# Slot attention and experts kernel: the later round's normed payload from a shift on VectorE and activations on ScalarE

## The chip, the cores and the metric

The kernel runs on one core of a Trainium2 chip. Times are device microseconds (us) of one launch; the figure compared is the median of the runs. The engines are TensorE (PE, with its weight loads PEld), VectorE (DVE), ScalarE (ACT), GpSimd (POOL) and SyncE (SP). Each has one program that it works through in order, and they wait for each other by semaphores.

## The reference, cut to what matters

```
x = x + slot_attention(layernorm(x), ctx)      # 3 rounds of attention and a GRU cell, per batch
x = x + moe(layernorm(x))

def layernorm(x): return (x - mean) / sqrt(var + 1e-5)

def moe(xt):                                    # 4096 tokens of 128 values, 8 experts, 2 per token
    logits = xt @ Wg
    idx1, idx2 = the two largest of logits
    xe[idx, pos] = xt                           # each pair's row, by expert
    ye = gelu(xe @ W1 + b1) @ W2 + b2
    return w1 * ye[idx1, pos1] + w2 * ye[idx2, pos2]
```

There are 32 batches of 128 tokens. The change concerns the second layernorm, whose result is the payload that goes to the experts.

## The kernel before

Four batches make a group; there are eight groups. Group g is worked by lane g % 4 in round g // 4, so round 0 holds groups 0 to 3 and the later round 1 holds groups 4 to 7. A tile named with a lane's number (`pay30`, `rstd23`, `shift3`) is lane 3's. A table gives each step its slot relative to its group's start (`BEFORE`, `UNIT`, `AFTER`), and each engine's program goes slot by slot and, within one, through a row of `if "step" in now` in an order written by hand. Slots order an engine's own queue only; across engines the semaphores count.

After its last GRU step a group goes through the steps of `AFTER`. `turn_h` (PE) transposes the state back. `add_x` (DVE) adds x, giving `x2`. `measure_2` (DVE) takes mean and variance plus epsilon into `moments2` and `rstd2`. `root_2` (POOL) raises `rstd2` to the power of minus one half, in place. `norm_2` writes the normed tokens to `pay`. `turn_2`, `copy_2` and `logits` (PE, ACT, PE) give the expert logits, and `choose` (DVE) the two experts of each token. `count` (PE) and `place` (DVE) give each pair its slot in the experts' buffer, `slot_u`. `pay` (POOL) writes the row numbers and copies the payload for the second choice. Then POOL scatters: eight indirect DMAs a group, one for each choice and batch, in `send_pairs`. The table `SENDS` says which of the 64 is issued in which slot: in slot 29 four ahead of POOL's other steps and ten behind them, in slot 30 three behind, in slot 31 four ahead and 14 behind.

In round 0 `norm_2` is on ACT: DVE forms `shift` = -mean * rstd2 (`shift_of_2`), and ACT computes rstd2 * x2 + shift, one activation a batch. In the later round DVE does all of it in `normed`, four `tensor_scalar` that subtract the mean and multiply. Groups 4 to 7 have this `norm_21` in slots 27 to 30, near the end of DVE's slot.

The experts' work is cut into tiles of 256 rows. Eight early tiles (0 to 7) take rows of the first four groups, 23 more take the rest in a last phase. In slot 30 each engine calls `begin_tiles(0)`, which starts tiles 0 to 2; `tile_step(0)` comes in slot 30 and `tile_step(1)` in slot 31, the others behind the last slot. For a tile SP loads the rows, PE transposes them (`turn_rows`, L627), ACT takes their high part (`split_rows`, L874, `h_hi`) and DVE the low part (`low_rows`, L1286, `h_lo`). DVE splits the first layer's weights in the same way (`split_w1`, L1267 to L1270, `u_hi` and `u_lo`; L1262 loads registers for it). PE does the first layer (L641 to L643), ACT the gelu (L885), PE the second layer (L656), DVE adds the bias (L1303), and POOL scatters the results (L1617), those of the early tiles too only behind all its token scatters. The last phase begins with tile 8, whose rows are loaded when every token scatter has landed.

On DVE in slot 30 the order is: `add_x` and `measure_2` of group 7, `begin_tiles(0)`, `choose` of group 6, `norm_2` of group 7, `tile_step(0)`, `place` of group 6.

Of the kernel before, what the change touches and what calls it, by code (L numbers as in the profile page):

```python
# [17 lines left out]
def xattn_moe_kernel(nc, x, ctx, proj, gru, columns, Wg, W1, b1, W2, b2, out):  # L18
# [16 lines left out]

    B, S, D = x.shape
    E, _, F = W1.shape
    TOP = 2
    T = B * S
    CAP = 2 * TOP * T // E  # L40
    NTOK = T // P
    GB = 4
# [30 lines left out]
    with ExitStack() as stack:  # L73
        def sb(name, shape, dt=F32):
            return stack.enter_context(nc.sbuf_tensor(name, shape, dt))
# [7 lines left out]
        def lane_sems(name):  # L83
            return [sem(f"{name}{l}") for l in range(LANES)]
# [55 lines left out]
        shift = [sb(f"shift{l}", [P, GB]) for l in range(LANES)]  # L140
# [5 lines left out]
        logits = sb("logits", [P, NTOK, E])  # L146
# [74 lines left out]
        s_pay, s_scat = lane_sems("payload_ready"), lane_sems("payload_scattered")  # L221
# [41 lines left out]
        def nth(l, n):  # L263

            return LANES * n + l + 1
# [5 lines left out]
        def h_of(l, n):  # L271

            return h_first[l] if n == ITERS else hT[l]

        def wait_h(eng, l, n):
# [3 lines left out]
            else:  # L279
# [17 lines left out]
        AFTER = [{"turn_h": 0, "add_x": 0, "measure_2": 1, "root_2": 2, "shift": 3, "norm_2": 3, "pay": 3,  # L297
                "turn_2": 3, "copy_2": 3, "logits": 3, "choose": 3, "count": 4, "place": 4},
                 {"turn_h": -1, "add_x": 0, "measure_2": 0, "root_2": 0, "norm_2": 0, "pay": 1, "turn_2": 1,
                "copy_2": 1, "logits": 1, "choose": 1, "count": 2, "place": 1}]  # L300

        plan = {}

# [51 lines left out]
        def at_slot(slot):  # L355

            return {step: lrn for (t, step), lrn in plan.items() if t == slot}
# [402 lines left out]
        def _(act):  # L760
# [6 lines left out]
            def copy_x(l, r, _):  # L767
                act.wait_ge(s_xT, nth(l, r))
                act.activation(h_of(l, ITERS * r)[:, :, :], (lane_bank[l] if r else bank_hn)[:, :], ACT.Copy).then_inc(s_h0, 1)
# [8 lines left out]
            def copy_v(l, r, _):  # L778
                act.wait_ge(s_v, nth(l, r))
                if r:  # L780
                    act.wait_ge(s_u, nth(l, ITERS * r - 1))
                act.activation(v[l][:, :, 0:D], lane_bank[l][:, :].rearrange("p (b d) -> p b d", b=GB), ACT.Copy)\
                    .then_inc(s_ve, 1)
# [12 lines left out]
            def square(l, _, n):  # L796
                wait_h(act, l, n)
                act.activation(work[l][:, :, :], hT[l][:, :, :], ACT.Square).then_inc(s_sq, 1)
# [19 lines left out]
            def tanh_z(l, _, n):  # L818
                act.wait_ge(s_Z, nth(l, n))
                act.activation(tz[l][:, :, :], bank_z[:, :], ACT.Tanh, bias=bias_rz[:, 1:2], scale=0.5).then_inc(s_tz, 1)  # L820
# [27 lines left out]

            def norm_2(l, r, _):
                act.wait_ge(s_fsh, nth(l, r))  # L850
                for b in range(GB):
                    last = act.activation(pay[l][0][:, b, 0:D], x2[:, GB * (LANES * r + l) + b, :], ACT.Identity,
                                          bias=shift[l][:, b:b + 1], scale=rstd2[l][:, b:b + 1])
                last.then_inc(s_fln, 1)
# [53 lines left out]
            for slot in range(SLOTS):  # L908
                now = at_slot(slot)
                if "square" in now:  # L910
                    square(*now["square"])
                if "tanh_z" in now:
                    tanh_z(*now["tanh_z"])
                if "copy_v0" in now:
                    copy_v(*now["copy_v0"])
                if "share" in now:
                    share(*now["share"])
                if "high_h" in now:
                    high_h(*now["high_h"])
                if "norm_20" in now:  # L920
                    norm_2(*now["norm_20"])
                if "square_c0" in now:
                    square_context(*now["square_c0"])
                if "copy_c0" in now:
                    copy_context(*now["copy_c0"])
                if "copy_kq0" in now:
                    copy_kq(*now["copy_kq0"])
                if "copy_x0" in now:
                    copy_x(*now["copy_x0"])
                if "square_c1" in now:  # L930
                    square_context(*now["square_c1"])
                if "tanh_n" in now:
                    tanh_n(*now["tanh_n"])
                if "tanh_r" in now:
                    tanh_r(*now["tanh_r"])
                if "copy_kq1" in now:
                    copy_kq(*now["copy_kq1"])
                if "copy_hn" in now:
                    copy_hn(*now["copy_hn"])
                if "copy_21" in now:  # L940
                    copy_2(*now["copy_21"])
                if "copy_20" in now:
                    copy_2(*now["copy_20"])
                if "copy_c1" in now:
                    copy_context(*now["copy_c1"])
                if "copy_v1" in now:
                    copy_v(*now["copy_v1"])
                clear(slot)
                if "high_u" in now:
                    high_u(*now["high_u"])  # L950
                if "copy_x1" in now:
                    copy_x(*now["copy_x1"])
                for j in STEPS.get(slot, [])[1:]:
                    tile_step(j)
                if slot == FIRST_SLOT:
                    begin_tiles(0)
                if "exp" in now:
                    exp(*now["exp"])
                for j in STEPS.get(slot, [])[:1]:
                    tile_step(j)  # L960
# [11 lines left out]
        def _(dve):  # L972
# [83 lines left out]
            def norm_2(l, r, _):  # L1056
                dve.wait_ge(s_frs, nth(l, r))
                dve.wait_ge(s_scat[l], 16 * TOP * GB * r)
                normed(LANES * r + l, pay[l][0], moments2[l], rstd2[l], s_fln)

            def shift_of_2(l, r, _):
                dve.wait_ge(s_frs, nth(l, r))
                dve.scalar_tensor_tensor(shift[l][:, :], moments2[l][:, :, 0], -1.0, rstd2[l][:, :], ALU.mult, ALU.mult)\
                    .then_inc(s_fsh, 1)
# [60 lines left out]
            def update(l, _, n):  # L1125
                dve.wait_ge(s_zh, nth(l, n))
                if n == ITERS:
                    dve.wait_ge(s_hf, nth(l, 0))
                dve.scalar_tensor_tensor(hT[l][:, :, :], hn[l][:, :, :], 0.5, tr[l][:, :, :], ALU.mult, ALU.add)\
                    .then_inc(s_h, 1)  # L1130
# [251 lines left out]
            for slot in range(SLOTS):  # L1382
                now = at_slot(slot)
# [41 lines left out]
                    times_z(*now["times_z"])  # L1425
                if "update" in now:
                    update(*now["update"])
                if slot == PLAN_SLOTS[0]:
                    count_tiles(0)
                if slot == PLAN_SLOTS[1]:  # L1430
# [16 lines left out]
                    gru_parts()  # L1447
                if "choose1" in now:
                    choose_experts(*now["choose1"])
                if "norm_21" in now:  # L1450
                    norm_2(*now["norm_21"])
                for j in STEPS.get(slot, [])[:1]:
                    tile_step(j)
                if "place1" in now:
# [203 lines left out]
```

## Time and profile before

| | us |
|---|---|
| median of 3 runs | 445.77 |
| lowest and highest | 445.48, 446.48 |
| the profiled execution's own time | 447.92 |
| span in its trace | 446.2 |
| busy: PE, DVE | 377.3, 345.8 |
| busy: POOL, ACT | 280.3, 262.8 |

The profile is of one execution. Its own time lies 2.15 us above the median and 1.72 above its span. Times in the trace count from the start of the span. The busy times are sums over stages that have different limits, so they don't tell which engine sets the end; the chain and the timelines do.

### The profile page before, as it was taken

The page shows a single profiled execution, that of the slowest core. Times are in us where ns is not written, and L with a number is a line of the kernel's source. Part 1 is how long each engine was busy: PE and PEld are TensorE (multiplying, and loading weights), DVE is VectorE, ACT ScalarE, POOL GpSimd, SP SyncE. Part 2 cuts the span into 40 slices and gives each one's busy share as a digit, 9 for nine tenths or more (in the row PEclk, how much of TensorE's full clock was granted, in tenths as well). Part 3 has the DMA queues.
Part 4 walks back from the last instruction along what each step waited for, and adds up shares of the span by engine and source line. Part 5 has one row for each costly group of instructions (what it writes and reads, how often), then busy time and mean ns, then how long its engine had stood idle before and what let it go on. Part 6 is the DMA issues. An engine that isn't in the chain of part 4 may idle for free.

```text
span 446.2 us, 8791 instructions
## 1 busy us (share of the span) xinstructions
PE 377.3 (85%) x2624; PEld 334.8 (75%) x2624; DVE 345.8 (77%) x1151; ACT 262.8 (59%) x721; POOL 280.3 (63%) x301
## 2 busy tenths in 40 slices
PE   2869989999999988989997748896799999998960
PEld 1548777878888877778886638885699899998960
DVE  5676887678889888888878996885477776789755
ACT  3647767767677886777876315441457555553520
POOL 4733567874734547777884888777777465545560
PEclk9999999999999998999999965999699999999995
DMA  8999968600000000000000013221322222652624
GB/s 238 318 355 358 348 253 270 238 1 0 2 2 0 2 0 25 19 19 24 30 27 0 30 36 102 74 59 55 113 85 84 66 79 88 181 149 61 187 80 141
DMA packets 43487, 46.88 MB, mean 105 GB/s; under 512 B 5270, under 2 KB 30873, under 8 KB 43440
## 3 DMA queue, kind: packets, MB, share of 16 engines
q1 hardware_dynamic: 30576, 20.98, 16.8%
q10 hardware_dynamic: 8320, 16.91, 10.5%
q0 software_dynamic: 4544, 8.44, 5.7%
q8 instruction: 21, 0.34, 0.3%
q14 instruction: 26, 0.21, 0.2%
HBM read 18.87 MB, written 28.34 MB: 106 GB/s over the span
## 4 chain that ended last, share of the span: by engine, by line
PE 59%; DVE 19%; POOL 9%; issue 7%; DMA 4%; ACT 1%; SPq 1%; DVEq 0%; POOLq 0%
PE bank_xn L656 13%; POOL expert_in L1541 5%; PE lane_bank L468 5%; PE lane_bank L521 4%; PE lane_bank L541 3%; PE bank_hn L627 2%; PE bank_z L641 2%; PE bank_r L641 2%; PE bank_r L642 2%; PE bank_r L643 2%; PE bank_z L642 2%; PE bank_z L643 2%; DVE stats L1010 2%; PE bank_r L473 2%; PE lane_bank L512 2%
## 5 line engine op out<-in xcount | busy, mean ns | idle before, releaser
L1617 POOL DMA_INDIRECT expert_rows<-results,dest x62 | 62.8, 1013 | 44.0 <-DVE results L1303 30.6
L656 PE MATMUL bank_xn<-hn,tz_all 128*128 128x128 f32 x624 | 77.0, 277 | 7.1 <-issue 7.0
L656 PEld LDWEIGHTS bank_xn<-hn,tz_all 128*128 128x128 f32 x624 | 72.7, 192 | 9.6 <-issue 9.5
L1541 POOL DMA_INDIRECT expert_in<-pay,slot_u x64 | 66.3, 1036 | 19.4 <-issue 19.2
L885 ACT ACTIVATE tz_all<-bank_r,b_now 128x256 f32<-128x256 f32 x78 | 32.7, 470 | 58.8 <-PE bank_r L643 58.6
L468 PE MATMUL lane_bank<-ident,work 128*128 128x128 f32 x240 | 37.2, 283 | 22.2 <-DVE work L1039 9.1
L468 PEld LDWEIGHTS lane_bank<-ident,work 128*128 128x128 f32 x240 | 27.7, 143 | 30.5 <-issue 12.1
L1562 POOL TENSOR_TENSOR prob<-prob,zinv 128x512 f32<-128x512 f32 x12 | 15.8, 1314 | 37.9 <-DVE zinv L1089 37.9
L844 ACT ACTIVATE prob<-lane_bank,peak 128x128 f32<-128x128 f32 x96 | 33.8, 372 | 3.8 <-DVE peak L1085 3.8
L1520 POOL TENSOR_TENSOR rms<-rms,neg_half 128x4 f32<-128x4 f32 x24 | 24.9, 1038 | 14.7 <-DVE rms L1073 13.8
L1081 DVE TENSOR_TENSOR work<-lane_bank,rms 128x512 f32<-128x512 f32 x24 | 16.6, 691 | 21.8 <-PE lane_bank L521 15.7
L885 ACT ACTIVATE tz_all<-bank_z,b_now 128x256 f32<-128x256 f32 x78 | 32.5, 473 | 0.0
L1571 POOL TENSOR_TENSOR h_lo<-hT,h_hi 128x512 fp32r<-128x512 f32 x20 | 26.0, 1299 | 6.3 <-ACT h_hi L804 6.1
L1267 DVE CAST u_hi<-w_sb 128x512 fp32r x39 | 17.5, 449 | 13.8 <-issue 10.7
L1270 DVE TENSOR_TENSOR u_lo<-w_sb,u_hi 128x512 fp32r<-128x512 f32 x39 | 27.3, 699 | 0.0
L830 ACT ACTIVATE hn<-bank_hn,bias_hn 128x512 f32<-128x512 f32 x24 | 16.4, 685 | 17.7 <-PE bank_hn L475 17.7
L874 ACT ACTIVATE h_hi<-bank_hn 128x256 fp32r<-128x256 f32 x39 | 14.9, 383 | 19.9 <-PE bank_hn L627 17.0
L641 PE MATMUL bank_r<-h_hi,u_hi 128*128 128x256 f32 x78 | 26.5, 340 | 0.1
L1567 POOL TENSOR_TENSOR hn<-hT,tr 128x512 f32<-128x512 f32 x20 | 26.0, 1302 | 0.4 <-ACT tr L834 0.4
L1303 DVE TENSOR_TENSOR results<-bank_xn,b_all 128x256 f32<-128x256 f32 x31 | 13.1, 423 | 16.9 <-PE bank_xn L656 16.7
L834 ACT ACTIVATE tr<-tr,col_in 128x512 f32<-128x512 f32 x24 | 17.2, 718 | 15.2 <-DVE tr L1117 15.1
L521 PEld LDWEIGHTS lane_bank<-kq,hT 128*128 128x128 f32 x160 | 21.4, 198 | 3.2 <-issue 1.9
(234 smaller groups left out, 1232.8 us busy)
## 6 DMA issues: line engine op xcount, KB each, us to landing
expert_in<-blank ACTq DMA_DIRECT2D x8, 2064.0 KB, 9.3
rows<-expert_in SPq DMA_DIRECT2D x39, 129.0 KB, 2.2
x<-in_x SPq DMA_DIRECT2D x8, 256.0 KB, 9.3
c_in<-in_ctx SPq DMA_DIRECT2D x8, 256.0 KB, 8.8
w_sb<-in_W SPq DMA_DIRECT2D x1, 2048.0 KB, 9.5
v<-expert_rows SPq DMA_DIRECT2D x8, 256.0 KB, 3.2
c_in<-expert_rows SPq DMA_DIRECT2D x8, 256.0 KB, 3.6
out<-x SPq DMA_DIRECT2D x8, 256.0 KB
```

Of the source, the lines that this page charges most:

```text
L468: last = pe.transpose(bank[:, b * P:(b + 1) * P], src[:, b, 0:P], ident[:, :])
L521: last = pe.matmul(lane_bank[l][:, b * P:(b + 1) * P], h_of(l, n)[:, b, :], kq[l][:, b, :], start=True, stop=True)
L641: pe.matmul(out, w1_hi[j % 2][:, cols], x_hi[j % 2][:, :], start=True, stop=False)
L656: last = pe.matmul(bank_out[:, i * D:(i + 1) * D], hidden[j % 2][:, c, P * i:P * i + P], w2_now[j % 2][:, c * D:(c + 1) * D], start=(i == ...
L844: last = act.activation(prob[l][:, b, :], lane_bank[l][:, b * P:(b + 1) * P], ACT.Exp, scale=-1.0, bias=peak[l][:, b:b + 1], accum_out=zsu ...
L885: last = act.activation(hidden[j % 2][:, c, :], bank_hid[half][:, at:at + ROWS], ACT.Gelu, bias=b1_now[j % 2][:, c:c + 1])
L1270: dve.tensor_tensor(w1_lo[j % 2][:, :], w1_flat[:, bass.ds(e * (F + FC), F)], w1_hi[j % 2].bitcast(F32), ALU.subtract).then_inc(s_wlo, 1)
L1520: pool.tensor_tensor(column[:, :], column[:, :], neg_half[:, :], ALU.pow).then_inc(done, 1)
L1541: pool.indirect_dma_start(xe_dram, bass.IndirectOffsetOnAxis(ap=slot_u[g][:, i:i + 1], axis=0), pay[l][c][:, b, :], None, bounds_check=las ...
L1567: pool.tensor_tensor(hn[l][:, :, :], h_of(l, n)[:, :, :], tr[l][:, :, :], ALU.subtract).then_inc(s_hmn, 1)
L1571: pool.tensor_tensor(h_lo[l][:, :, :], h_of(l, n)[:, :, :], h_hi[l][:, :, :].bitcast(F32), ALU.subtract)\
L1617: pool.indirect_dma_start(y_dram, bass.IndirectOffsetOnAxis(ap=dest_of(j)[:, i:i + 1], axis=0), results_of(j)[:, i, :], None, bounds_check ...
```

## The change

The later round gets a step `shift` in DVE's program, in slots 27 to 30 for groups 4 to 7, right behind `update` and ahead of the plan's steps, `low_u` and `begin_tiles(0)`. `norm_2` of the later round leaves DVE, and ACT has it behind `high_u` and `copy_x`, ahead of the tiles' steps. ACT's `norm_2` now waits in the later round for the scatters of the lane's former payload too, as DVE's did.

```
@@ -297,7 +297,7 @@
         AFTER = [{"turn_h": 0, "add_x": 0, "measure_2": 1, "root_2": 2, "shift": 3, "norm_2": 3, "pay": 3,
                 "turn_2": 3, "copy_2": 3, "logits": 3, "choose": 3, "count": 4, "place": 4},
                  {"turn_h": -1, "add_x": 0, "measure_2": 0, "root_2": 0, "norm_2": 0, "pay": 1, "turn_2": 1,
-                "copy_2": 1, "logits": 1, "choose": 1, "count": 2, "place": 1}]
+                "copy_2": 1, "logits": 1, "choose": 1, "count": 2, "place": 1, "shift": 0}]
 
         plan = {}
 
@@ -848,6 +848,8 @@
 
             def norm_2(l, r, _):
                 act.wait_ge(s_fsh, nth(l, r))
+                if r:
+                    act.wait_ge(s_scat[l], 16 * TOP * GB * r)
                 for b in range(GB):
                     last = act.activation(pay[l][0][:, b, 0:D], x2[:, GB * (LANES * r + l) + b, :], ACT.Identity,
                                           bias=shift[l][:, b:b + 1], scale=rstd2[l][:, b:b + 1])
@@ -950,6 +952,8 @@
                     high_u(*now["high_u"])
                 if "copy_x1" in now:
                     copy_x(*now["copy_x1"])
+                if "norm_21" in now:
+                    norm_2(*now["norm_21"])
                 for j in STEPS.get(slot, [])[1:]:
                     tile_step(j)
                 if slot == FIRST_SLOT:
@@ -1425,6 +1429,8 @@
                     times_z(*now["times_z"])
                 if "update" in now:
                     update(*now["update"])
+                if "shift1" in now:
+                    shift_of_2(*now["shift1"])
                 if slot == PLAN_SLOTS[0]:
                     count_tiles(0)
                 if slot == PLAN_SLOTS[1]:
@@ -1447,8 +1453,6 @@
                     gru_parts()
                 if "choose1" in now:
                     choose_experts(*now["choose1"])
-                if "norm_21" in now:
-                    norm_2(*now["norm_21"])
                 for j in STEPS.get(slot, [])[:1]:
                     tile_step(j)
                 if "place1" in now:
```

DVE in slot 30, before: `rstd23` is group 7's variance, `u_hi0` and `u_lo0` are weights of tile 0, `h_lo0` and `h_lo1` the low parts of the rows of tiles 0 and 1.

```order
L1014 BN_AGGR moments23<-stats3 128x2
L1014 BN_AGGR moments23<-stats3 128x2 x3
L1017 TENSOR_SCALAR rstd23<-moments23 128x4
L1262 TENSOR_LOAD tile_expert
L1262 ISA x2
L1267 ISA
L1267 COPY u_hi0<-w1_sb 128x512
L1268 ISA
L1268 COPY b1_now0<-w1_sb 128x4
L1270 TENSOR_TENSOR u_lo0<-w1_sb,u_hi0 128x512
L1286 TENSOR_TENSOR h_lo0<-bank_hn,h_hi0 128x256
L1286 TENSOR_TENSOR h_lo1<-bank_hn,h_hi1 128x256
```

And now:

```order
L1018 BN_AGGR moments23<-stats3 128x2
L1018 BN_AGGR moments23<-stats3 128x2 x3
L1021 TENSOR_SCALAR rstd23<-moments23 128x4
L1067 SCALAR_TENSOR_TENSOR shift3<-moments23,rstd23 128x4
L1266 TENSOR_LOAD tile_expert
L1266 ISA x2
L1271 ISA
L1271 COPY u_hi0<-w1_sb 128x512
L1272 ISA
L1272 COPY b1_now0<-w1_sb 128x4
L1274 TENSOR_TENSOR u_lo0<-w1_sb,u_hi0 128x512
```

One row has come in, the shift of group 7, between its variance and all that DVE does for the first early tiles.

Later in the same slot on DVE, before: the end of the choice of group 6 (`chosen`) and the norm of group 7 (`pay30`).

```order
L1144 MAX_INDEX top8_at<-top8,logits 128x8
L1144 MAX_INDEX top8_at<-top8,logits 128x8 x3
L1149 TENSOR_TENSOR chosen<-top8_at,iota_f 128x64
L1155 TENSOR_TENSOR chosen<-chosen 128x32
L1031 TENSOR_SCALAR pay30<-x2,moments23,rstd23 128x128
L1031 TENSOR_SCALAR pay30<-x2,moments23,rstd23 128x128 x3
L1262 TENSOR_LOAD tile_expert
L1262 ISA x2
```

And now:

```order
L1148 MAX_INDEX top8_at<-top8,logits 128x8
L1148 MAX_INDEX top8_at<-top8,logits 128x8 x3
L1153 TENSOR_TENSOR chosen<-top8_at,iota_f 128x64
L1159 TENSOR_TENSOR chosen<-chosen 128x32
L1266 TENSOR_LOAD tile_expert
L1266 ISA x2
```

The norm, four instructions in two rows, is gone from between the choice and tile 0's step.

ACT in slots 29 and 30, before: `prob1` and `prob2` are the copies for the logits of groups 5 and 6, `h_hi0` and `h_hi1` the high parts of the rows of tiles 0 and 1.

```order
L834 ACTIVATE tr3<-tr3,col_in 128x512
L859 ACTIVATE prob1<-lane_bank1 128x512
L859 ACTIVATE prob2<-lane_bank2 128x512
L874 ACTIVATE h_hi0<-bank_hn 128x256
L874 ACTIVATE h_hi1<-bank_hn 128x256
L885 ACT_TABLE_LOAD
```

And now:

```order
L834 ACTIVATE tr3<-tr3,col_in 128x512
L861 ACTIVATE prob1<-lane_bank1 128x512
L854 ACTIVATE pay20<-x2,shift2,rstd22 128x128
L854 ACTIVATE pay20<-x2,shift2,rstd22 128x128 x3
L861 ACTIVATE prob2<-lane_bank2 128x512
L854 ACTIVATE pay30<-x2,shift3,rstd23 128x128
L854 ACTIVATE pay30<-x2,shift3,rstd23 128x128 x3
L876 ACTIVATE h_hi0<-bank_hn 128x256
L876 ACTIVATE h_hi1<-bank_hn 128x256
L887 ACT_TABLE_LOAD
```

The norms of groups 6 and 7 have come in, that of group 7 ahead of the high parts.

POOL in slots 29 and 30, in an order that both kernels share: `rstd22` and `rstd23` are the roots of groups 6 and 7.

```order
L1520 TENSOR_TENSOR rstd22<-rstd22,neg_half 128x4
L1541 DMA expert_in<-pay31,slot_u3 32768x129
L1541 DMA expert_in<-pay00,slot_u4 32768x129 x4
L1541 DMA expert_in<-pay01,slot_u4 32768x129 x4
L1541 DMA expert_in<-pay10,slot_u5 32768x129
L1528 IOTA pay20 128x4
L1528 IOTA pay21 128x4
L1531 COPY pay21<-pay20 128x4x128
L1520 TENSOR_TENSOR rstd23<-rstd23,neg_half 128x4
L1541 DMA expert_in<-pay10,slot_u5 32768x129 x3
```

Nothing has moved here: the root of group 7 stands behind ten scatters, two row numberings and a payload copy.

## Rows read from the trace of the kernel before

**Rows 1.** The page's part 4, the chain that ended last, by engine:
```profile
PE 59%; DVE 19%; POOL 9%; issue 7%; DMA 4%; ACT 1%; SPq 1%; DVEq 0%; POOLq 0%
```

**Rows 2.** The chain in order of time: start, length, what:
```profile
307.43 4.07 DMA expert_in<-pay,slot_u
```

**Rows 3.** Windows: stretch, length, busy PE, PEld, DVE, ACT, POOL; PEclk, DMA share, GB/s:
```profile
25.00:26.00 1.00, 0.50 (x5) 0.50 (x6) 1.00 (x4) 0.66 (x2) 0.39 (x1) 1.00 1.05 363
260.00:271.00 11.00, 6.79 (x31) 5.49 (x31) 9.73 (x42) 0.98 (x2) 9.13 (x9) 0.50 0.24 68
284.00:304.00 20.00, 17.01 (x143) 16.24 (x144) 17.01 (x59) 8.25 (x22) 15.56 (x19) 1.00 0.23 64
316.00:317.00 1.00, 0.80 (x4) 0.83 (x5) 0.06 (x1) 0.10 (x1) 0.69 (x2) 0.50 0.56 166
330.00:430.00 100.00, 95.41 (x817) 93.66 (x815) 75.99 (x236) 55.30 (x139) 58.00 (x58) 1.00 0.38 110
```

**Rows 4.** Timeline, DVE, slots 30 and 31: start, length, line, what [idle before]:
```profile
269.69 0.43 DVE L1267 CAST u_hi<-w_sb 128x512 fp32r x1 [0.88 <-issue]
...
270.77 0.42 DVE L1286 TENSOR_TENSOR h_lo<-bank_hn,h_hi 128x256 fp32r<-128x256 f32 x1
...
275.78 0.18 DVE L1135 COPY logits<-lane_bank 128x32 f32<-128x32 f32 x1
...
277.91 1.30 DVE L1031 TENSOR_SCALAR pay<-x,moments,rstd 128x128 f32<-128x128 f32 x4 [0.39 <-POOL rstd L1520]
...
278.94 0.54 DVE L1267 CAST u_hi<-w_sb 128x512 fp32r x1
...
282.06 0.17 DVE L1180 CAST slot_u<-places 128x8 uint32<-128x8 f32 x1
```

**Rows 5.** Timeline, POOL, the same stretch:
```profile
269.75 1.22 POOL L1541 DMA_INDIRECT expert_in<-pay,slot_u  x1 [0.30 <-issue]
...
276.81 1.06 POOL L1520 TENSOR_TENSOR rstd<-rstd,neg_half 128x4 f32<-128x4 f32 x1
...
288.00 0.99 POOL L1541 DMA_INDIRECT expert_in<-pay,slot_u  x1 [0.17 <-DVE slot_u L1180]
```

**Rows 6.** Timeline, DVE and ACT, shift and norm of an earlier group:
```profile
151.36 0.15 DVE L1063 SCALAR_TENSOR_TENSOR shift<-moments,rstd 128x4 f32<-128x4 f32 x1
...
153.79 1.65 ACT L852 ACTIVATE pay<-x,shift,rstd 128x128 f32<-128x128 f32 x4
...
155.33 0.72 ACT L834 ACTIVATE tr<-tr,col_in 128x512 f32<-128x512 f32 x1
```

**Rows 7.** Timeline, PE, DVE and ACT, end of early tiles, last phase:
```profile
308.03 2.02 PE L656 MATMUL bank_xn<-hn,tz_all 128*128 128x128 f32 x16 [0.67 <-issue]
...
310.99 0.43 DVE L1267 CAST u_hi<-w_sb 128x512 fp32r x1 [0.36 <-issue]
...
314.49 0.69 PE L627 MATMUL bank_hn<-ident,rows 128*128 128x128 f32 x2 [4.43 <-DMA rows<-expert_in]
...
315.22 0.38 ACT L874 ACTIVATE h_hi<-bank_hn 128x256 fp32r<-128x256 f32 x1 [8.93 <-PE bank_hn L627]
...
315.63 0.42 DVE L1286 TENSOR_TENSOR h_lo<-bank_hn,h_hi 128x256 fp32r<-128x256 f32 x1 [3.49 <-ACT h_hi L874]
...
316.20 0.66 PE L627 MATMUL bank_hn<-ident,rows 128*128 128x128 f32 x2 [1.02 <-DVE h_lo L1286]
...
318.53 0.69 DVE L1270 TENSOR_TENSOR u_lo<-w_sb,u_hi 128x512 fp32r<-128x512 f32 x1
...
322.21 1.95 PE L656 MATMUL bank_xn<-hn,tz_all 128*128 128x128 f32 x16
...
323.91 0.36 PE L641 MATMUL bank_r<-h_hi,u_hi 128*128 128x256 f32 x1
...
325.65 1.95 PE L656 MATMUL bank_xn<-hn,tz_all 128*128 128x128 f32 x16
```

**Rows 8.** Timeline, PE, near the start of the span:
```profile
25.50 0.66 PE L468 MATMUL lane_bank<-ident,work 128*128 128x128 f32 x4 [2.21 <-DVE work L1039]
```

More of the change, by code:

```diff
@@ L299, in xattn_moe_kernel @@
                  {"turn_h": -1, "add_x": 0, "measure_2": 0, "root_2": 0, "norm_2": 0, "pay": 1, "turn_2": 1,
-                "copy_2": 1, "logits": 1, "choose": 1, "count": 2, "place": 1}]
+                "copy_2": 1, "logits": 1, "choose": 1, "count": 2, "place": 1, "shift": 0}]
         plan = {}
@@ L850, in norm_2 @@
                 act.wait_ge(s_fsh, nth(l, r))
+                if r:
+                    act.wait_ge(s_scat[l], 16 * TOP * GB * r)
                 for b in range(GB):
@@ L952, in _ @@
                     copy_x(*now["copy_x1"])
+                if "norm_21" in now:
+                    norm_2(*now["norm_21"])
                 for j in STEPS.get(slot, [])[1:]:
@@ L1427, in _ @@
                     update(*now["update"])
+                if "shift1" in now:
+                    shift_of_2(*now["shift1"])
                 if slot == PLAN_SLOTS[0]:
@@ L1449, in _ @@
                     choose_experts(*now["choose1"])
-                if "norm_21" in now:
-                    norm_2(*now["norm_21"])
                 for j in STEPS.get(slot, [])[:1]:
```

## The prediction

> **What bounds the kernel now.** I read the page's chain first, then the chain in order of time, then the timelines of POOL, DVE, ACT and PE around the changed place. TensorE holds most of the chain [rows 1]. From 330 to 430 us it is busy 95.41 of 100 us at full clock [rows 3], working through the expert tiles of the last phase, so a delay of the start of that phase goes through to the end. What sets this start stands in [rows 2]: POOL's last scatter of tokens is issued at 307.43, lands 4.07 us later, the rows come back, and PE turns tile 8 at 314.49 [rows 7]. POOL is nearly without a break before that: in 260 to 271 it is busy 9.13 of 11 us, DVE 9.73, ACT only 0.98 [rows 3]. So here are two full engines and an empty one, and the change moves work from a full one to the empty one. Beside POOL's chain runs a second one: the eight early tiles, which start near 269 and whose last product is begun at 308.03 [rows 7]. It ends at 308.03 + 2.02 = 310.05, some 4.4 us before 314.49. That difference is all the slack that the early tiles have.
>
> **What is removed and added.** Four blocks of four tensor_scalar leave DVE; the last of them holds DVE from 277.91 to 278.94, 1.03 us [rows 4]. In come four shifts on DVE of 0.15 us and four blocks on ACT; the earlier round has both forms. There the ACT block starts at 153.79 and the next instruction at 155.33, so a block costs ACT 1.54 us [rows 6].
>
> Groups 4 to 6 first. Their blocks land where ACT is idle, and DVE gets back about 1 us each. I count this at nothing. The next DVE step behind each of the removed blocks waits for PE: the addition of x for the transposed state, and the placing for the counting product, which itself waits for the choice. The moved shift can wait there for POOL's root, which lasts 1.06 us [rows 5], and with its own 0.15 makes the choice up to 1.2 us later, about what the removed block gives. If the one or the other lay bare, the bounds are a loss of 2 times 1.2 - 1.03 us and a gain of 3 times 1.03 us; the first lies within the forecast's range, the second is a rival's.
>
> **Group 7 is another matter.** In the order of before, DVE goes from the variance of group 7 straight to the first early tile and norms the group later. Its root stands on POOL behind ten scatters and starts only at 276.81, lasting 1.06 us [rows 5]. In the new order the shift of group 7 stands ahead of the early tiles, and it waits for that root. DVE is there at 269.69 - 0.88 = 268.81 [rows 4] and must wait to 277.87, about 9 us, and all of the early tiles' work on DVE is queued behind it. ACT norms group 7 ahead of the first high part of rows, and is held too. PE gets nothing to do until both have gone on. SP's queue has no instruction moved.
>
> Step by step:
> - The root ends at 277.87 if nothing changes. One of POOL's scatters there takes 1.22 us beside DVE's weight copy at 269.69, where the one at 288.00 takes 0.99 [rows 4, 5]; with DVE standing still I take 0.25 us off: 277.62.
> - Shift from 277.67 to 277.82 (0.15 us), ACT's block from 277.88, the high part of rows 1.54 us later at 279.42. The low part on DVE follows the start of the high part by 315.63 - 315.22 = 0.41 us [rows 7]: 279.83. By DVE's own row it would be 277.82 + 0.88 + 1.08 = 279.78 (0.88 us of register loads, then 270.77 - 269.69), so ACT and DVE arrive together. Before, the low part started at 270.77 [rows 4]. The early tiles are **9.05 us late**.
> - Do they catch up? From 284 to 304 DVE is busy 17.01 of 20 us and PE as long [rows 3], with tiles, choices and the plan of the last phase. Group 7's block goes from between the choice of group 6 and tile 0, which with its wait of 0.39 us gives back 1.42 us there [rows 4]. But the next group's choice waits for PE's logits, and these hang on PE's second product of tile 0, which is 9.05 us late. So I let nothing be caught up: the last early tile ends at 310.05 + 9.05 = 319.10.
> - POOL meanwhile needs the slots of group 6 at 288.00 [rows 5]. DVE forms them at 282.06 [rows 4], that is 6.28 us after the choice began at 275.78. Now 6.28 - 1.42 + 0.3 (register loads no longer hidden) = 5.16 us after 284.83, so at 289.99, ready at 290.2. POOL stands about 2.2 us. The last scatter goes to 309.6 and the rows of tile 8 are there at 314.49 + 2.2 = **316.7**. This is a floor of about +2.2 us for the last phase, but the early tiles' 319.10 is later.
> - Start of the last phase on DVE: weight copy of tile 8 at 310.99 + 9.05 = 320.04, low part of rows 1.08 us later at 321.12. Before, this waited for the rows until 315.63 [rows 7]. So **+5.49 us**: 9.05 less the slack of 3.56 on DVE.
> - Clock. Before, PE has been idle for 4.4 us ahead of 314.49, and the granted clock is 0.50 (the level of 1.2 GHz) in 316 to 317 [rows 3]. Now it is busy until 319.10, turns the rows of tile 8 until about 319.5 and is wanted again at 316.20 + 5.49 = 321.69, after 2.2 us. A gap of 2.21 us before 25.50 left the clock at 1.00 [rows 3, 8]. I take full clock (2.4 GHz). Then the turn of the second tile's rows, 0.66 us at half clock, takes about 0.28 us less, and the second weight copy's low part starts at 318.53 + 5.49 - 0.28 = 323.74 and ends 0.69 us later (its duration in the same row) at 324.43. From the first product of a tile to its second layer is 325.65 - 323.91 = 1.74 us at full clock. So the second layer of tile 8 starts at 324.45 + 1.74 = 326.19 instead of 322.21 [rows 7]: **+3.98 us**, or +5.5 where the clock stays at half. Beyond it PE is the bound, and this goes through.
>
> **Sum.** 446.2 us span + 4.0 = 450.2. The profiled execution took 447.92 with what lies around the span, so 451.9 of its kind; the median of the three runs is 445.77, 2.15 us less, and 445.77 + 4.0 = **449.8 us**.
>
> One rule of the Trainium skill stands against my reading. [Rows 3] show DVE busy 9.73 of 11 us and ACT 0.98. "Perfetto Trace Analysis", section Optimizing Scalar/DVE Operations, says that where DVE is saturated it may pay to give work to the scalar engine though DVE would be quicker at it. By the rule alone the time would fall, as in the second rival. A second rule is in "SBUF — State Buffer", section Who interferes with whom: a tensor_scalar in DVE's fast mode locks GpSimd out of a shared port, and ACT has its own. The stretched scatter of 1.22 us in [rows 5] agrees in direction, and the 0.25 us in the first step is all that I give it.
>
> **Rivals.**
> 1. The clock stays at half when the last phase begins, or the early tiles lose more while PE comes back from its longer pause. Time: 445.77 + 5.5 = 451.3, up to 452 with further losses. For it: PE has only the turn of two tiles' rows to do between 319.1 and 322. Against it: the gap of 2.21 us in [rows 8], which cost no clock.
> 2. Faster: DVE was the limit and the shift finds its root done. Then DVE gains up to three blocks before the early tiles, 3 x 1.03 = 3.1 us less 4 x 0.15 for the shifts, and POOL may win 0.25 us: 445.77 - 2.75 = 443.0. It decides at one point: the root of group 7 has to end before DVE is there at 268.8. It stands behind ten scatters of about 1 us each, so I hold this for nearly excluded.
> 3. The early tiles catch up: their lag of 9 us falls under 6.6 because waits between PE, ACT and DVE vanish. Then POOL's floor decides, +2.2 us: 448.0. If POOL doesn't stand either, because the slots of group 6 come in time, no change: 445.8. Against it: DVE has little idle time in 284 to 304 [rows 3].
>
> **How the numbers follow.** Forecast (+3.2 to +4.9) 0.60; rival 1 0.20; rival 3 with a loss of 1 to 3.2 us 0.12; rival 3 without one 0.04; faster 0.04. The range goes from 448.0 (POOL's floor) to 451.9 (half clock and 0.6 us more). A difference of 0.2%, 0.9 us, is about what a measurement can tell from none here: faster 0.04, same 0.04, slower 0.92.
>
> **What the profile of after would show.** DVE idle for about 9 us before the shift at about 277.7, released by POOL's root. ACT's block behind it. The first low part at about 279.8 and the last early product ending at about 319.1. One idle time on POOL of about 2 us before a scatter near 290. PE's tile 8 gated by DVE's low part and no longer by the DMA. Granted clock 1.00 at 322 to 324. I am wrong if DVE doesn't wait, if the early tiles end before about 317, or if the last phase gives time back.

## The result, and the profile after

| | before | after |
|---|---|---|
| first comparison: median (runs) | 446.12 us (4) | 452.93 us (4) |
| ratio, 95% interval | | 1.0138 [1.0109, 1.0167] |
| profiled execution, its span | 447.92, 446.2 us | 452.69, 451.0 us |

The kernel became slower. The forecast was 449.8 us with a range up to 451.9; the time lies above the range. The medians are 6.8 us apart and the ratio of the runs makes it 1.38%, or 6.2 us, where 4.0 was forecast. The sign and the mechanism are as forecast; the size, in medians, is not.

The windows of after, with the columns of [rows 3]:

```profile
260.00:271.00 11.00, 6.73 (x31) 5.49 (x31) 6.96 (x40) 2.83 (x7) 9.29 (x12) 0.50 0.21 65
271.00:279.00 8.00, 0.07 (x1) 0.00 (x0) 0.16 (x1) 0.31 (x1) 6.59 (x10) 0.50 0.26 77
284.00:304.00 20.00, 18.35 (x155) 17.36 (x155) 17.74 (x79) 9.98 (x27) 13.13 (x16) 0.98 0.25 71
323.00:324.00 1.00, 1.00 (x6) 1.00 (x6) 0.69 (x3) 0.81 (x2) 0.90 (x1) 0.50 0.20 66
330.00:430.00 100.00, 95.83 (x822) 94.24 (x821) 78.64 (x241) 56.82 (x143) 57.76 (x58) 1.00 0.37 107
```

In 260 to 271 DVE falls from 9.73 to 6.96 us, and from 271 to 279 it does one instruction of 0.16 us, PE none but a remainder. ACT, which has the norms now, is at 2.83 of 11. POOL alone goes on. In 330 to 430 PE is busy 95.83 us, as before (95.41): the last phase is PE's, as it was.

The timeline of DVE after, for [rows 4] (the last two rows are the start of the choice of group 6 and its slots):

```profile
269.63 0.17 DVE L1021 TENSOR_SCALAR rstd<-moments 128x4 f32<-128x4 f32 x1
...
278.49 0.16 DVE L1067 SCALAR_TENSOR_TENSOR shift<-moments,rstd 128x4 f32<-128x4 f32 x1 [8.69 <-POOL rstd L1524]
...
279.54 0.43 DVE L1271 CAST u_hi<-w_sb 128x512 fp32r x1 [0.88 <-issue]
...
280.65 0.41 DVE L1290 TENSOR_TENSOR h_lo<-bank_hn,h_hi 128x256 fp32r<-128x256 f32 x1
...
285.65 0.18 DVE L1139 COPY logits<-lane_bank 128x32 f32<-128x32 f32 x1
...
291.23 0.17 DVE L1184 CAST slot_u<-places 128x8 uint32<-128x8 f32 x1
```

That of POOL, for [rows 5]:

```profile
277.40 1.05 POOL L1524 TENSOR_TENSOR rstd<-rstd,neg_half 128x4 f32<-128x4 f32 x1
...
287.52 0.65 POOL L1535 COPY pay<-pay 128x512 f32<-128x512 f32 x1
...
291.68 0.99 POOL L1545 DMA_INDIRECT expert_in<-pay,slot_u  x1 [3.51 <-DVE slot_u L1184]
...
311.30 1.05 POOL L1545 DMA_INDIRECT expert_in<-pay,slot_u  x1 [0.30 <-issue]
```

And of ACT: norm of group 7, high part of the first rows:

```profile
278.69 1.65 ACT L854 ACTIVATE pay<-x,shift,rstd 128x128 f32<-128x128 f32 x4 [10.69 <-DVE shift L1067]
...
280.24 0.36 ACT L876 ACTIVATE h_hi<-bank_hn 128x256 fp32r<-128x256 f32 x1
```

Read them together. DVE has the variance of group 7 at 269.63 and then stands 8.69 us, released by POOL's root, which ran at 277.40 behind its ten scatters. ACT starts its block 0.04 us behind the shift's end, and 1.55 us later the high part. The first low part of rows starts at 280.65. The choice of group 6 begins at 285.65 instead of 275.78, so its slots come at 291.23, and POOL, done with the payload at 288.17, stands 3.51 us for them. Its last scatter is issued at 311.30.

The end of the early tiles and the start of the last phase, PE, for [rows 7]:

```profile
317.10 2.02 PE L656 MATMUL bank_xn<-hn,tz_all 128*128 128x128 f32 x16 [0.67 <-issue]
...
318.96 0.38 PE L627 MATMUL bank_hn<-ident,rows 128*128 128x128 f32 x2
...
321.70 0.41 PE L627 MATMUL bank_hn<-ident,rows 128*128 128x128 f32 x2 [2.35 <-DVE h_lo L1290]
...
324.01 0.63 PE L627 MATMUL bank_hn<-ident,rows 128*128 128x128 f32 x2
...
326.92 1.95 PE L656 MATMUL bank_xn<-hn,tz_all 128*128 128x128 f32 x16
```

and DVE there:

```profile
320.06 0.43 DVE L1271 CAST u_hi<-w_sb 128x512 fp32r x1 [0.37 <-issue]
...
321.13 0.42 DVE L1290 TENSOR_TENSOR h_lo<-bank_hn,h_hi 128x256 fp32r<-128x256 f32 x1
```

PE turns the rows of tile 8 at 318.96, directly behind tile 7's second layer: nothing waits for the DMA any more. The next turn, at 321.70, waits 2.35 us for DVE's low part, which stands behind DVE's weight copy at 320.06. By 324.01 the turn takes 0.63 us instead of 0.38, and the window 323 to 324 shows a granted clock of 0.50.

**A common origin.** The two executions differ before they reach the first changed instruction, the shift of group 4 at 246.20. POOL's first step of this stretch, in before and in after:

```profile
241.43 1.29 POOL L1571 TENSOR_TENSOR h_lo<-hT,h_hi 128x512 fp32r<-128x512 f32 x1 [6.07 <-ACT h_hi L804]
```

```profile
242.33 1.28 POOL L1575 TENSOR_TENSOR h_lo<-hT,h_hi 128x512 fp32r<-128x512 f32 x1 [6.06 <-ACT h_hi L804]
```

After is 0.90 us late there, and no edit can be the reason. So I count all milestones from this row's start, the origin. It also makes the traces of all experiments comparable:

| kernel (trace) | origin | root of group 7 | first low part | last scatter issued | second layer of tile 8 | end of span |
|---|---|---|---|---|---|---|
| before | 241.43 | 35.38 | 29.34 | 66.00 | 80.78 | 204.8 |
| before_again | 241.61 | 35.37 | 29.42 | 66.00 | 81.12 | 206.2 |
| after | 242.33 | 35.07 | 38.32 | 68.97 | 84.59 | 208.7 |
| after_again | 241.44 | 35.02 | 38.26 | 68.90 | 84.66 | 208.8 |
| after_third | 242.65 | 35.05 | 38.30 | 68.93 | 84.66 | 209.0 |
| sends_5 | 241.44 | 28.65 | 31.89 | 65.53 | 80.00 | 204.0 |
| sends_13 | 243.68 | 38.85 | 42.11 | 72.62 | 88.50 | 212.7 |
| act_late | 240.39 | 35.02 | 38.28 | 68.91 | 84.71 | 208.5 |
| after_warm | 242.90 | 35.01 | 38.25 | 68.88 | 83.86 | 207.9 |
| groups_4_to_6 | 240.92 | 35.12 | 29.39 | 65.81 | 80.56 | 204.7 |
| late_shift | 243.03 | 35.00 | 29.82 | 65.77 | 78.31 | 202.8 |
| late_shift_again | 242.40 | 35.00 | 29.80 | 65.82 | 79.21 | 203.3 |
| late_warm | 240.97 | 34.94 | 29.81 | 66.15 | 77.76 | 202.6 |
| late_warm_again | 241.33 | 34.91 | 29.79 | 66.13 | 77.74 | 202.7 |

The columns behind the origin are us counted from it; each is the start of the instruction named, read from the timelines, less the origin. From the origin to tile 8's second layer, after takes 84.6 us and before 80.8: 3.8 us more. From there to the end both need 124 us (before_again 125.1).

### The profile page after: what moved, and what is told of

Same layout as the page of the kernel before. It is cut to its first block, busy times and chain, and to the rows that moved or that the text cites. A ratio compares the mean times of both kernels' runs of the same rounds, so it can differ in the third digit from the quotient of the medians.

```text
span 451.0 us, 8795 instructions
## 1 busy us (share of the span) xinstructions
PE 376.0 (83%) x2624; PEld 333.7 (74%) x2624; DVE 341.8 (76%) x1139; ACT 269.3 (60%) x737; POOL 280.0 (62%) x301
## 4 chain that ended last, share of the span: by engine, by line
PE 61%; DVE 18%; POOL 8%; issue 7%; DMA 2%; ACT 2%; SPq 0%; DVEq 0%; POOLq 0%
PE bank_xn L656 15%; PE lane_bank L468 5%; POOL expert_in L1545 4%; PE lane_bank L521 4%; PE lane_bank L541 3%; PE bank_r L641 2%; PE bank_z L641 2%; PE bank_r L643 2%; PE bank_z L643 2%; PE bank_z L642 2%; PE bank_r L642 2%; PE bank_hn L627 2%; PE bank_r L473 2%; PE lane_bank L493 2%; PE lane_bank L512 2%
## 5 line engine op out<-in xcount | busy, mean ns | idle before, releaser
L627 PE MATMUL bank_hn<-ident,rows 128*128 128x128 f32 x78 | 16.0, 288 | 12.9 <-DVE h_lo L1290 12.5
L810 ACT ACTIVATE u_hi<-lane_bank 128x512 fp32r<-128x512 f32 x24 | 14.4, 598 | 15.9 <-PE lane_bank L468 15.9
```

What stands on the lines that cost most here:

```text
L627: last = pe.transpose(bank_rows[:, P * i:P * i + P], tile_rows(j)[:, i, 0:D], ident[:, :])
```

## The experiments

My theory: the shift of group 7 waits for POOL's root, and the early tiles wait with it; the end moves by their lateness less the slack. Rivals: the loss is a fixed price of the order or of ACT's block ahead of the rows; or it lies in the slower path of groups 4 to 6. A `...` in an edit marks lines left out.

### The two kernels again

No edit. After is compared two more times, and before is run against itself.

> The kernel before, unchanged, for a second trace and for the spread of its runs. The forecast's sum put the difference of two profiled spans (now 4.8 us) on a median. If the traces differ by chance, this trace shows a span nearer to 444 us, and names the place: the clock's return in tile 0 or in tile 8 earlier than at 277 and 321 us. If the profile shown was typical, its span is again 446 us and the clock comes back at the same places.

> The changed kernel, unchanged. Theory (DVE stands 9 us for the root of group 7, and all early tiles behind it): the ratio is 1.010 to 1.016, DVE is idle for 8.5 to 9 us ahead of the shift at about 278, the early tiles end at about 319, POOL stands 3 to 4 us ahead of the scatter of group 6. A rival puts part of the loss on something that one execution happened to have: the ratio then falls to 1.010 or below with the same idle times.

> The changed kernel, unchanged, for a third comparison: the first two gave ratios of 1.0138 and 1.009, and the traces a difference of 3.9 us counted from POOL's first step of the stretch (from 80.8 to 84.6 us to tile 8's second layer). Theory (nothing but the lateness of the early tiles, less the slack): 1.008 to 1.011. If the rest of the first result (6.2 us) was real, 1.012 or more again, and something upstream or in the tail is slower too.

| | median (runs) | before in the same comparison (runs) | ratio, 95% interval |
|---|---|---|---|
| before_again | 448.02 us (12) | 447.78 us (32) | 0.9993 [0.9959, 1.0027] |
| after_again | 452.24 us (9) | 447.78 us (32) | 1.0090 [1.0057, 1.0123] |
| after_third | 452.93 us (6) | 447.32 us (23) | 1.0110 [1.0074, 1.0146] |

What I expected of before_again, a shorter span and an earlier clock, did not come: its span is 447.8 us. The clock in tile 0 and tile 8 came back as in the first trace, and 1.1 us more fell behind tile 8's second layer. Of these, 0.7 us lie in one step: from the second layer of tile 10 to that of tile 11 it took 4.61 us, in the first trace 3.91, and 4.17 to 4.18 in the three traces of after. The runs of before go from 445.18 to 451.02 us in this comparison, while the first three of the table ahead of the prediction were 445.48 to 446.48. The idle time on DVE was 8.69, 8.64 and 8.68 us in the three traces of after, and tile 8's second layer 84.6 to 84.7 us from the origin: the changed stretch repeats to 0.1 us in them. By these ratios the second comparison gives 4.0 us and the third 4.9 (the medians are 4.5 and 5.6 apart). The intervals of all three overlap at 1.011 to 1.012.

### Only the place of the shift

On DVE `shift1` goes behind `choose1`, where the norm was; on ACT `norm_21` goes behind `begin_tiles(0)`. ACT still forms the payload. Two steps move here; the kernel in "DVE's wait without ACT's" moves only ACT's.

```
 # DVE
-                if "shift1" in now:
-                    shift_of_2(*now["shift1"])
                 ...
                 if "choose1" in now:
                     choose_experts(*now["choose1"])
+                if "shift1" in now:
+                    shift_of_2(*now["shift1"])
 # ACT
-                if "norm_21" in now:
-                    norm_2(*now["norm_21"])
                 ...
                 if slot == FIRST_SLOT:
                     begin_tiles(0)
+                if "norm_21" in now:
+                    norm_2(*now["norm_21"])
```

> The changed kernel with the later round's shift where DVE had its norm (behind the choice, behind the start of the early tiles) and ACT's norm behind its start of the early tiles; the payload is still formed by ACT. Theory (only the place of the shift costs): the 9 us of idle time on DVE ahead of the first early tile are gone, tile 8 waits for the scatters again, 445 to 447 us, ratio 0.998 to 1.003. Rival (ACT's slower norm and the longer path from shift to payload cost by themselves, in groups 4 to 6 too): 448 to 450 us. Rival (DVE was the bound and gets four blocks back): 443 us.

> The kernel with the late shift again: ratio 0.994 to 0.997, if its gain over before (0.9954 in one comparison, 2 us) is real. By the traces it gains 2.0 to 2.5 us from POOL's first step to tile 8's second layer.

Measured: 446.40 us of 12 runs, ratio 0.9954 [0.9929, 0.9980], and again 447.04, ratio 0.9984 [0.9959, 1.0009]. DVE's timeline:

```profile
270.00 0.17 DVE L1021 TENSOR_SCALAR rstd<-moments 128x4 f32<-128x4 f32 x1
...
271.05 0.43 DVE L1271 CAST u_hi<-w_sb 128x512 fp32r x1 [0.88 <-issue]
...
272.85 0.42 DVE L1290 TENSOR_TENSOR h_lo<-bank_hn,h_hi 128x256 fp32r<-128x256 f32 x1 [0.65 <-ACT h_hi L876]
...
279.52 0.16 DVE L1067 SCALAR_TENSOR_TENSOR shift<-moments,rstd 128x4 f32<-128x4 f32 x1
```

The register loads of the first early tile follow the variance at once, and the shift at 279.52 finds its root done. All of the loss is gone while ACT still has the norms. So neither ACT's slower block nor the longer path costs anything here, with both placed behind the start of the early tiles. Whether this kernel beats before is less sure: one interval says so, the other includes 1.

### How long the root keeps them waiting

The number of scatters ahead of group 7's root, in `SENDS` of the changed kernel; their order and total stay.

```
 # sends_5
-27: (0, 2), 28: (1, 1), 29: (4, 10), 30: (0, 3)
+27: (0, 2), 28: (1, 1), 29: (4, 5), 30: (0, 8)
 # sends_13
-27: (0, 2), 28: (1, 1), 29: (4, 10), 30: (0, 3)
+27: (0, 2), 28: (1, 1), 29: (4, 13)
```

> The changed kernel with five of the ten scatters that stand ahead of group 7's root on POOL moved behind it; their number and order is the same, the shift stays ahead of the early tiles. Theory: the root ends near 272.5 instead of 278, DVE stands about 3 us, the early tiles are 3 us late, less than the 3.56 us of slack on DVE; POOL does not stand for group 6's slots. 445.5 to 447.5 us. Rival (the shift or ACT's norm ahead of the tiles costs without the wait): 450 us or more. If the early tiles hold the start of the last phase in any case, about 449.

> The changed kernel with thirteen instead of ten scatters on POOL ahead of group 7's root. Theory (the early tiles wait for the root, one for one): the root, the shift and the first low part come 3 times 1.28 = 3.8 us later, DVE stands 12.5 us, and all of it reaches the end, since the slack is spent: 3.8 us over the changed kernel, 456 us, ratio to before about 1.018. Rival (the loss is a fixed cost of the order, not the length of the wait): no more than 1 us over the changed kernel.

Measured: sends_5 447.27 us of 12 runs, ratio 0.9990 [0.9960, 1.0021]; sends_13 456.46 us of 6 runs, ratio 1.0201 [1.0167, 1.0235]. DVE's shift of group 7 in sends_5, then in sends_13:

```profile
271.18 0.16 DVE L1067 SCALAR_TENSOR_TENSOR shift<-moments,rstd 128x4 f32<-128x4 f32 x1 [2.21 <-POOL rstd L1524]
```

```profile
283.63 0.16 DVE L1067 SCALAR_TENSOR_TENSOR shift<-moments,rstd 128x4 f32<-128x4 f32 x1 [12.52 <-POOL rstd L1524]
```

The wait is 2.21, 8.69 and 12.52 us with 5, 10 and 13 scatters. From after to sends_13 the first low part moves from 38.3 to 42.1 and tile 8's second layer from 84.6 to 88.5: one for one. With 5 the low part is 2.55 us later than in before, less than the slack of 3.56, and tile 8 is not later. It is even 0.8 us earlier (80.0 against 80.8): the granted clock at tile 8 is back at 1.00 from 319 on, in before from 322 on. A fixed price of the order would have kept sends_5 at 450 us or more. In sends_13 POOL stands 6.91 us for group 6's slots and still is not the last to arrive.

### DVE's wait without ACT's

The norm on ACT behind `begin_tiles(0)` as above; DVE's shift stays early.

```
 # ACT
-                if "norm_21" in now:
-                    norm_2(*now["norm_21"])
                 ...
                 if slot == FIRST_SLOT:
                     begin_tiles(0)
+                if "norm_21" in now:
+                    norm_2(*now["norm_21"])
```

> The changed kernel with ACT's norm of the later round behind its start of the early tiles; DVE's shift stays ahead of them. Theory (DVE alone holds the early tiles; by its own row it is there only 0.05 us ahead of ACT): DVE stands the same 8.7 us and the time is that of the changed kernel within 1 us, ratio 1.007 to 1.013. Rival (ACT's block ahead of the rows is what costs): half or more of the loss is gone, ratio under 1.005.

Measured: 453.31 us of 6 runs, ratio 1.0131 [1.0096, 1.0167], a bit more than expected, but its interval and that of after overlap. ACT now takes the high part at 269.72, nine us before DVE's low part. DVE there:

```profile
276.51 0.16 DVE L1067 SCALAR_TENSOR_TENSOR shift<-moments,rstd 128x4 f32<-128x4 f32 x1 [8.68 <-POOL rstd L1524]
...
277.56 0.43 DVE L1271 CAST u_hi<-w_sb 128x512 fp32r x1 [0.89 <-issue]
...
278.67 0.41 DVE L1290 TENSOR_TENSOR h_lo<-bank_hn,h_hi 128x256 fp32r<-128x256 f32 x1
```

The first low part is at 38.28 from the origin against 38.32. ACT's block ahead of the rows costs nothing as long as DVE stands; the forecast had both arrive within 0.05 us.

### Groups 4 to 6 alone

`shift1` and ACT's `norm_21` run for lanes 0 to 2 only; lane 3 (group 7) has DVE's norm at the old place, behind a wait for the third norm.

```
 # ACT
-                if "norm_21" in now:
+                if "norm_21" in now and now["norm_21"][0] < 3:
 # DVE
-                if "shift1" in now:
+                if "shift1" in now and now["shift1"][0] < 3:
 # DVE, behind choose1
+                if "norm_21" in now and now["norm_21"][0] == 3:
+                    dve.wait_ge(s_fln, nth(2, 1))
+                    norm_2(*now["norm_21"])
```

> The change for groups 4, 5 and 6 alone; group 7 is normed by DVE where it was. Theory (groups 4 to 6 count nothing on the path, and relieve POOL of DVE's fast mode a little): no wait ahead of the first early tile, 0 to 1 us faster than before, ratio 0.997 to 1.0. Rival (their shift waits for the roots and costs 2 times up to 0.4 us): ratio 1.001 to 1.002. If the gain of the kernel with the late shift comes from these groups, this has it too: ratio 0.995.

Measured: 447.32 us of 12 runs, ratio 1.0016 [0.9989, 1.0042]. In the trace the last scatter is issued 0.2 us earlier than before, tile 8's second layer comes 0.2 us earlier. Three quarters of the change do nothing that the trace shows, and the interval, from 0.5 us faster to 1.9 us slower, includes none.

### The clock at tile 8

Transposes of the identity into a bank that nobody reads, in PE's idle time: in after_warm 16 behind the rows of tile 8, in late_warm 12 ahead of them and 8 behind, in the kernel with the late shift.

```
 # PE, late_warm
+            def warm(k, times):
+                if k == LAST:
+                    lane_free(0)
+                    for _ in range(times):
+                        pe.transpose(lane_bank[0][:, 0:P], ident[:, :], ident[:, :])
 # PE, begin_tiles
                 j = PHASE_FIRST[k]
+                warm(k, 12)
                 turn_rows(j)
+                warm(k, 8)
                 turn_rows(j + 1)
```

> The changed kernel with 16 transposes of the identity that nobody reads on PE, between the rows of tile 8 and of tile 9, where PE stood idle for 2.35 us before the granted clock fell to half at 322.8. Theory (the fall follows that idle time and costs 0.7 us): clock 1.00 throughout, tile 8's second layer 5.1 us behind DVE's low part of its rows instead of 5.8, 0.7 us faster than the changed kernel. Rival (the clock falls by what went on before): no difference.

> The kernel with the late shift, and 12 transposes of the identity that nobody reads on PE ahead of the rows of tile 8 and 8 behind them, in what was idle time of PE. Theory (the half clock at the start of the last phase comes from that idle time and costs 12 products at 0.21 instead of 0.12 us, and some of the next): granted clock 1.00 from 316 to 321, 1 to 1.5 us faster than the kernel with the late shift, 444.5 to 445.5 us, ratio to before 0.992 to 0.994. Rival (the clock does not answer to so little work, or DVE's weight copy holds tile 9 anyway): as the kernel with the late shift.

> The late shift with the transposes again, on the same chip as the one without: 0.5 us faster than that by the traces (77.8 against 78.3 us to tile 8's second layer), ratio 0.993 to 0.996. The comparison of before, 0.9975, says no gain over the late shift alone.

After_warm: 452.65 us of 6 runs, ratio 1.0101 [1.0063, 1.0140]. Its window at tile 8's first layer, where that of after has 0.50:

```profile
323.00:324.00 1.00, 1.00 (x11) 1.00 (x9) 0.62 (x2) 0.67 (x3) 0.69 (x2) 1.00 0.20 66
```

and PE there:

```profile
319.67 1.91 PE L666 MATMUL lane_bank<-ident 128*128 128x128 f32 x16
...
322.19 0.41 PE L627 MATMUL bank_hn<-ident,rows 128*128 128x128 f32 x2 [0.61 <-DVE h_lo L1298]
...
323.86 0.38 PE L627 MATMUL bank_hn<-ident,rows 128*128 128x128 f32 x2
...
326.76 1.95 PE L656 MATMUL bank_xn<-hn,tz_all 128*128 128x128 f32 x16
```

The turn takes 0.38 us again, and tile 8's second layer is at 83.86 against 84.6: the half clock costs about 0.75 us, and it stays away when the idle time is filled, as expected. In medians this doesn't show. Late_warm gave 445.92 us (12 runs, 0.9975 [0.9951, 0.9999]) and 447.00 (12 runs, 0.9994 [0.9970, 1.0018]); its traces are the shortest of all, 443.6 and 444.0 us, and reach tile 8's second layer at 77.7 to 77.8, but on one chip with the late shift it is not faster than that (447.00 and 447.04). I had expected 0.5 us or more. The spans tell a part of why. On that chip their mean is 444.7 us against 445.1 with the late shift alone, in the direction expected though not clear of noise. The time outside the span is 1.7 to 1.8 us on average in every kernel without the transposes and 1.95 to 2.1 us in the three comparisons with them, which takes up what the spans gain. Where that time goes is not shown.

## Why the prediction was right or wrong

Right, with what they measured, counted from the origin where two traces are compared (a forecast time less 241.43):

- DVE stands for the root: about 9 us forecast, 8.69 measured.
- The root ends at 277.62 by the forecast, 36.19 from the origin; in after it starts at 35.07 and lasts 1.05, so 36.12. POOL's scatter at 270.56, which stands where that of 1.22 us in [rows 5] stood, took 0.97 us with DVE idle, so the stretch is gone. The Trainium skill says that a copy or cast on DVE in a two-port mode can lock GpSimd out of a shared port for the whole instruction ("SBUF — State Buffer", section Who interferes with whom). The 0.97 us beside an idle DVE, against 1.22 beside its weight copy, agree in direction.
- The first low part: 38.40 forecast, 38.32 measured; the early tiles are 8.98 us late instead of 9.05.
- Groups 4 to 6 count nothing: in the trace of the kernel that has only them tile 8 comes 0.2 us earlier. Its runs leave up to 1.9 us open, but sends_5 and the late shift have the norms of these groups on ACT too, and neither has a median above that of before.
- ACT and DVE arrive together at the first tile: in after the low part follows the start of the high part by 0.41 us, without a wait on DVE, and act_late, where the high part comes nine us earlier, has the low part at the same place within 0.04 us.
- PE is the bound from tile 8 on, and the loss goes through: 124 us from tile 8's second layer to the end in before and after.
- Tile 8's second layer: 84.76 forecast (326.19), 84.59 measured.

Mis-sized:

- "So I let nothing be caught up": the second layer of tile 7 starts at 317.10, 74.77 from the origin, and not at 317.08, or 75.65. Of the 8.98 us 0.8 are regained. PE's clock came back within tile 0, 3.9 us behind the first turn that followed the wait (281.21, full in 285 to 286), where before it took 5.6 us (271.33, full in 277 to 278).
- "I take full clock": the clock fell at tile 8, between 322 and 323. The second layer came 5.79 us behind DVE's low part (326.92 - 321.13) and not 5.07. after_warm puts its price at 0.75 us. The forecast's reason was [rows 8], one gap in one trace. All 14 traces have this gap of 2.21 to 2.22 us, and in two of them the clock fell right behind it; one is shown in the last section. The 0.8 us regained and this price nearly cancel, so the sum of 3.98 met 3.8 partly by luck.
- "POOL stands about 2.2 us": 3.51. The scatter that waits for them starts 0.6 us later from the origin than forecast (49.35 against 48.77), and POOL was ready for it 0.7 us earlier than at the 288.00 of the forecast (45.84 against 46.57). It was on no path: the last scatter is issued at 311.30, 7.7 us before tile 8's rows are turned.

**The step that failed is the sum at the end: both of its terms were too small, and the range had no room for it.** As the prediction put it: "the median of the three runs is 445.77, 2.15 us less, and 445.77 + 4.0" gives the forecast. Over all runs that list a span, before has a median of 447.4 us (90 runs, from 444.6 to 451.0) and after one of 452.7 (19 runs).

- The base, 445.77, is 1.6 us below the first of these. Those three runs, 445.48 to 446.48, lie at the low end of what before does: its median was 447.78 us in 32 runs, 446.89 in 23 and 447.32 in 23 others. In the first comparison itself a fourth run moved it to 446.12.
- The increment, 4.0, is 1.3 us below the distance of the two, 5.3. The three comparisons give 6.2, 4.0 and 4.9 us by their ratios.
- The range, "to 451.9 (half clock and 0.6 us more)", held only doubts about the mechanism, none for the runs; 452.93 is 1.0 us above it.

The base's spread goes with the granted clock. In 30 of the 90 runs it is 0.961 or more over the whole span, and their spans are 444.2 us on average; in 14 it is 0.953 or less, and they are 447.7.

What the increment lacks stays open in part. The traces give only 3.5 to 3.9 us to tile 8's second layer and 2.5 to 4.2 us to the end of the span. The spans of all runs tell on which side the rest lies. The three traced executions of after (450.2, 451.0 and 451.6 us) are like the others of after, whose mean is 450.9. The two of before (446.2 and 447.8) are both longer than its mean of 445.7. So it is before that has faster executions than those traced, and none of them was traced; what they do faster, and why the changed kernel, whose clock is at most 0.958 in 19 runs, doesn't have them, is not shown.

Of the rivals, the half clock came true in part but cost half of what I gave it; POOL as the last to arrive, early tiles that catch up, and the faster kernel did not come. DVE was busy 9.73 of 11 us, and three blocks fewer on it gave nothing that can be measured. The Trainium skill says that where DVE is saturated it may make sense to give some of its work to the scalar engine ("Perfetto Trace Analysis", section Optimizing Scalar/DVE Operations). No gain is shown here: groups 4 to 6 alone have a ratio of 1.0016, and the late shift 0.9954 and 0.9984, of which only the first is clear of 1.

## What to carry to other kernels

A step that is moved on one engine brings its wait along. Before placing it, read from the trace when the thing it waits for is ready on the other engine, and put it behind all the work that doesn't need it; here nine microseconds of idle DVE came from one instruction of 0.16 us. The engine's busy share doesn't tell this, the order of the queue behind the wait does. And when a forecast is put on a median of three runs, the spread of the unchanged kernel belongs in the range.

## What the runs showed of the hardware that I had not expected

- The same work reaches the same point at different times: the origin of the table lies between 240.39 and 243.68 us in 14 traces, all ahead of any edit. It goes with stretches of half clock ahead of it. Seven traces have none there, and their origins are 240.39 to 241.61. Five have 4 to 5 us of it from 174 to 180 (before, after, after_third and both of the late shift), with 241.43 to 243.03. After_warm has about 8 us of it from 26 to 34, with 242.90, and sends_13 has both, with 243.68.
- Whether the clock falls behind a gap is not settled by the gap's length. A gap of 2.21 us before 25.50 left PE's clock at full in before [rows 8]. The same gap in after_warm was followed by the level of 1.2 GHz, here the row behind it and the window of 27 to 28 us:

```profile
25.45 0.65 PE L468 MATMUL lane_bank<-ident,work 128*128 128x128 f32 x4 [2.21 <-DVE work L1051]
...
27.00:28.00 1.00, 0.17 (x1) 0.00 (x0) 1.00 (x2) 0.69 (x1) 0.83 (x1) 0.50 0.97 322
```

  So it was in sends_13, and not in the other 12 traces. One of 2.35 us before 321.70, with a turn of rows and tile 7 ahead of it, was followed by half clock at 323 in after.
- The last scatter landed 4.07 us behind its start in before [rows 2], and 2.30 and 3.03 us in the two traces of the late shift, as their chains of waits show (start, us, what):

```profile
308.80 2.30 DMA expert_in<-pay,slot_u
...
308.22 3.03 DMA expert_in<-pay,slot_u
```

  POOL's last scatter came only 0.2 us earlier there (65.77 and 65.82 against 66.00), so most of what this kernel gained to tile 8 (2.5 and 1.6 us) lies in landings and not in what the edit moved. Why they differ stays open.
